# Loading the second pair of tokens ahead of the modulation weights, and moving its statistics and a bias row

## The edit

The load of pair 1's tokens goes out second. VectorE takes their sums before it normalises pair 0, and their moments after it. The low part of the bias row is computed right after the modulation columns are read. `KEEP_WARM`, the filler products after the first turn, goes from two to one.

```diff
-KEEP_WARM = 2
+KEEP_WARM = 1
...
             sp.dma_start(x[:, 0:2, :], xv[:, 0:2, :]).then_inc(x_loaded[0], 16)
+            sp.dma_start(x[:, 2:4, :], xv[:, 2:4, :]).then_inc(x_loaded[1], 16)
             for v in (CA, SA):
                 sp.dma_start(wm[:, v, :, :], wm_in[:, v, :, :]).then_inc(wm_a_loaded[v], 16)
             sp.dma_start(w_kv[:, :, :], w_kv_in).then_inc(w_kv_loaded, 16)
-            sp.dma_start(x[:, 2:4, :], xv[:, 2:4, :]).then_inc(x_loaded[1], 16)
             sp.dma_start(wm[:, GA, :, :], wm_in[:, GA, :, :]).then_inc(wm_ga_loaded, 16)
...
             norm_moments(0, 0)
+            dve.wait_ge(x_loaded[1], 16)
+            norm_sums(0, 1)
             norm_apply(0, 0)
+            norm_moments(0, 1)
             dve.wait_ge(w_kv_loaded, 16)
             w_hi_part(1, slice(0, 2 * D))
             dve.wait_ge(mod_summed, 2)
             nc.vector.tensor_scalar(scale1[:, :], first_mods(CA), 1.0, None, ALU.add).then_inc(mod_a_ready, 1)
             nc.vector.tensor_copy(mod[:, SA, :], first_mods(SA)).then_inc(mod_a_ready, 1)
-            dve.wait_ge(x_loaded[1], 16)
-            norm_stats(0, 1)
+            dve.wait_ge(brow_hi_ready, 1)
+            nc.vector.tensor_tensor(brow_r[32:33, :], brow[32:33, :], brow_r[32:33, :].bitcast(F32), ALU.subtract
+                                    ).then_inc(brow_lo_ready, 1)
             high_hm0(0, 0)
...
             w_lo_part(1, slice(0, 2 * D))
-            dve.wait_ge(brow_hi_ready, 1)
-            nc.vector.tensor_tensor(brow_r[32:33, :], brow[32:33, :], brow_r[32:33, :].bitcast(F32), ALU.subtract
-                                    ).then_inc(brow_lo_ready, 1)
             dve.wait_ge(x_loaded[2], 16)
```

## The program it belongs to

```python
mod = (_silu(L0_c) @ L0_wmod).reshape(L0_c.shape[0], 6, 1, -1)
sa, ca, ga, sb, cb, gb = (mod[:, i] for i in range(6))
ga = (2 * (ga >= 0) - 1) * jnp.maximum(jnp.abs(ga), 0.25)     # gb likewise
h = _layernorm(x) * (1 + ca) + sa
x = x + ga * attn(h)      # Q, K, V = h @ W_in.T + b_in; A = sum over tokens of K / |K| * V
h = _layernorm(x) * (1 + cb) + sb
x = x + gb * ffn(h)       # sigmoid(h @ w1q.T) * (h @ w2q.T) @ w3q.T
```

## The kernel as it stood

| what | value |
|---|---|
| time, median of 3 runs | 84.6 us (84.42 to 84.72) |
| the profiled execution | 84.41 us, span 82.5 us |
| busy: TensorE, VectorE, ScalarE, GpSimd | 93%, 83%, 66%, 17% of the span |
| chain that ended last | TensorE 53%, VectorE 20%, ScalarE 9%, issue 7%, DMA 6% |
| granted clock of TensorE | full in all 40 slices |
| KV weights, from issue to landing | 6.0 us (512 KB) |
| low part of the bias row on VectorE | 0.68 us, at 12.43 us |
| statistics of pair 1 on VectorE | 0.75 us, at 8.80 us |

### One profiled run, no edit

The page is one execution under the profiler, slowest core; times in us unless marked ns, Lnnn a source line. Parts: engine busy times, 40 slices in busy tenths (PEclk is TensorE's granted clock), DMA queues, the critical chain, the costliest instruction groups (busy, mean ns, idle before and its releaser), DMA issues.

```text
span 82.5 us, 1415 instructions
## 1 busy us (share of the span) xinstructions
PE 76.8 (93%) x468; PEld 66.4 (81%) x468; DVE 68.9 (83%) x183; ACT 54.6 (66%) x107; POOL 14.3 (17%) x23
## 2 busy tenths in 40 slices
PE   2999999989999999999999989999999999999940
PEld 2749786577888888988988879988999889999930
DVE  2035999789999889999999999966999999999960
ACT  0613775949999979999999468899956769300000
POOL 4003120528708631000303031200000000000000
PEclk9999999999999999999999999999999999999999
DMA  0899999999900000000000000000000000003351
GB/s 15 140 334 379 431 411 411 420 409 401 404 33 8 0 4 0 0 0 0 8 0 0 0 0 0 0 0 0 8 0 0 0 4 0 0 0 125 135 193 64
DMA packets 3323, 8.95 MB, mean 108 GB/s; under 512 B 370, under 2 KB 754, under 8 KB 3316
## 3 DMA queue, kind: packets, MB, share of 16 engines
q1 hardware_dynamic: 3168, 8.78, 28.4%
q10 hardware_dynamic: 148, 0.07, 0.4%
HBM read 7.81 MB, written 1.05 MB: 107 GB/s over the span
## 4 chain that ended last, share of the span: by engine, by line
PE 53%; DVE 20%; ACT 9%; issue 7%; DMA 6%; POOL 1%; ACTq 0%
PE bank L1038 24%; PE bank L1090 7%; PE bank L843 6%; PE bank L1094 6%; DMA x<-x_in 6%; PE bank L837 4%; PE bank L823 4%; ACT hm L277 3%; DVE w12q L557 3%; ACT kv_in L328 3%; DVE stats L425 3%; ACT sq_junk L332 2%; DVE xn L454 2%; DVE qc L649 2%; DVE x L689 2%
## 5 line engine op out<-in xcount | busy, mean ns | idle before, releaser
L1038 PE MATMUL bank<-hm_hi,w12q 128*128 128x256 f32 (+1 forms) x68 | 16.3, 321 | 0.3 <-ACT hm L277 0.3
L1038 PE MATMUL bank<-hm_lo,w12q 128*128 128x256 f32 (+1 forms) x68 | 15.7, 312 | 0.0
L1038 PEld LDWEIGHTS bank<-hm_hi,w12q 128*128 128x128 f32 x68 | 10.8, 188 | 1.6 <-DVE hm_lo L472 0.5
L777 POOL TENSOR_TENSOR rstd<-var_eps,minus_half 128x2 f32<-128x2 f32 x8 | 6.3, 794 | 31.6 <-DVE var_eps L435 31.6
L1038 PEld LDWEIGHTS bank<-hm_lo,w12q 128*128 128x128 f32 x68 | 11.0, 188 | 0.9
L1090 PE MATMUL bank<-w3q,hid_hi 128*128 128x256 f32 x48 | 10.7, 283 | 0.0
L277 ACT ACTIVATE hm<-bank,mod,scale 128x256 f32<-128x256 f32 x16 | 8.1, 560 | 3.7 <-PE bank L837 3.6
L1094 PE MATMUL bank<-w3q,hid_lo 128*128 128x256 f32 x40 | 9.9, 283 | 0.0
L425 DVE BATCH_NORM_STATS2 stats<-x 128x6 f32<-128x256 f32 x16 | 6.0, 416 | 4.3 <-DMA x<-x_in 4.1
L394 ACT ACTIVATE sig<-bank 128x512 f32<-128x512 f32 (+1 forms) x12 | 7.1, 593 | 3.6 <-PE bank L1038 3.5
L718 DVE TENSOR_TENSOR hid<-bank,sig 128x512 f32<-128x512 f32 (+1 forms) x12 | 8.3, 689 | 1.4 <-ACT sig L394 1.1
(11 more groups left out here) (103 smaller groups left out, 157.8 us busy)
## 6 DMA issues: line engine op xcount, KB each, us to landing
w<-w_in SPq DMA_DIRECT2D x2, 704.0 KB, 9.4
wm<-wm_in SPq DMA_DIRECT2D x3, 256.0 KB, 5.2
wm<-wm_in SPq DMA_DIRECT2D x1, 768.0 KB, 12.0
w<-w_in SPq DMA_DIRECT2D x1, 768.0 KB, 15.0
out<-x SPq DMA_DIRECT2D x3, 256.0 KB, 2.1
x<-x_in SPq DMA_DIRECT2D x2, 256.0 KB, 5.5
w_kv<-w_kv_in SPq DMA_DIRECT2D x1, 512.0 KB, 6.0
x<-x_in SPq DMA_DIRECT2D x1, 512.0 KB, 7.0
```

The costliest lines, as they stand in the source:

```text
L1038: last = nc.tensor.matmul(up_bank[n % 3][m][:, cs], w12q[:, k, c0[m]:c0[m] + P], t[:, k, h * N + cs.start:h * N + cs.stop], start=(i == 0 ...
```

## On the chip

New time over old: 1.0020, so close to no change.

The changed kernel takes 84.75 us (median) against 84.56 us for the kernel before in the same comparison: a ratio of 1.0020, 95% interval 1.0012 to 1.0029, so 0.2% slower. The profiled execution took 84.82 us, with a span of 82.9 us.

What follows compares the result with a forecast made beforehand. The prediction took data, then TensorE, to bound the start. Loads 0.65 us later, less one filler, would start the KV products about 0.2 us later; about 0.15 us would reach the end: 84.75 us, range 84.2 to 85.2.

Steps and rivals of the forecast that it cites:

- the 0.2 us that it named: First pair's KV products on TensorE: start about 0.2 us later, with one filler instead of two already counted.
- the 0.24 us of the filler: TensorE after the first turn: one filler instead of two takes 0.24 us less before the GA products.
- the work moved on VectorE: VectorE sheds 0.75 us of statistics after modulation and 0.68 us of bias work before the third pair's statistics.
- The delay of the loads: Load queue: 256 KB put ahead of CA, SA and the KV weights makes each land 0.65 us later; GA unchanged.
- The start of the CA products: TensorE: CA lands near 6.8 us, so its products start 0.4 to 0.5 us later than 6.33.
- The prediction's way to a faster kernel: CA lands well before 6.33 us, hiding the reordering; earlier statistics save 0.4 us: 84.2 us; over 0.3% faster, chance 0.27.
- The turn: TensorE after the CA and SA products, which end near 8.8 us: ends near 9.45 us instead of 9.02.
- The way into the KV products: TensorE: later products, turn and one filler end near 9.7 us against GA's 9.49, so KV products start 0.2 us later.
- Late KV weights and late modulation weights overlap: Before the first KV products: late KV weights delay the scale about as much as the products are delayed, so both overlap.
- The moved work mostly fills waits: VectorE and ScalarE: shed work and rstd about 0.5 us earlier mostly fill waits; pair 1's turn follows ten KV products.

## Looking back

### Why the prediction was right

**The number, and luck.** The prediction gave 84.75 us, and 84.75 us was measured, against 84.56 for the kernel before. That it fits to the digit is luck. Its sum took the delay of the loads at some 0.44 us where the KV products start (the 0.2 us that it named and the 0.24 us of the filler), and gave back 0.24 us for the filler taken out and about 0.05 us for the work moved on VectorE. Measured, the load order alone costs about 0.38 us, the filler gives nothing that shows, and some 0.2 us come back from elsewhere: two mis-sized terms all but cancel.

**The main cause.** The kernel is 0.2% slower because 256 KB of tokens that are not needed yet were put ahead of weights that are. With that load moved alone, the kernel before takes 85.02 us, 0.45% above itself (interval 0.31 to 0.60%), about 0.0045 x 84.6 = 0.38 us. The other parts of the change together give back about 0.25 of the 0.45% (0.1 to 0.4, by both intervals), some 0.2 us, and 0.20% (0.12 to 0.29%), 0.19 us by the medians, is left.

**The delay of the loads, predicted as 0.65 us: right.** The KV weights were there at 8.79 us instead of 8.15, 0.64 later, and the CA weights landed at 6.85 us instead of about 6.16, 0.69 later (6.8 and 6.15 had been predicted). GA, with as many bytes ahead of it as before, took 6.4 us to land in both traces. Loads of one queue are served in the order of issue here, and 256 KB in 0.64 us are some 410 GB/s. By the Trainium skill's page "DMA: Bandwidth & Descriptors", section "Queues, rings and completion order", descriptors are consumed in ring order on each engine; the shift of both loads agrees. By the fabric ceiling of 435 GB/s in the Trainium skill's page "DMA: Bandwidth & Descriptors", section "Specifications", 256 KB would take an estimated 0.60 us; the trace shows 0.64, and single slices of 0.35 us in its row of transfers read up to 467 GB/s.

**The start of the CA products, predicted 0.4 to 0.5 us later: mis-sized, it was 0.66.** They started at 6.99 us instead of 6.33. Before, the weights were there 0.17 us ahead of silu, for which the products waited; after, the products started 0.14 us behind the landing, for which the prediction had put down nothing. The prediction's way to a faster kernel, that CA lands well before 6.33 us and hides the new order, falls with that: 0.17 us could not hide 0.69.

**The turn (the transposition of pair 0), predicted to end near 9.45 us: right by two errors that cancel.** It ended at 9.45 in the trace. The CA and SA products ended at 9.01 (6.99 + 2.02) where 8.8 had been predicted, but the turn ended 0.44 us behind them, where it had been 0.64 before (9.02 against 8.38).

**The way into the KV products: the step that failed, though the sum came out.** The prediction had the KV products of the first pair start 0.2 us later because turn, filler and GA products end later on TensorE. They did start 0.18 us later (10.59 against 10.41), but the delay came by the operand: the scale-and-shift of the first pair started at 9.55 us instead of 9.12, and hm_hi and hm_lo, the high and the low part of its result, follow it, and the products follow them. hm_lo came at 10.93 instead of 10.51, TensorE's weight load waited 0.35 us for it, and the first ten KV products were through 0.38 us later (13.34 against 12.96, the ends of the 2.70 us from 10.64 and of the 2.31 us from 10.65). So the filler that was taken out saved nothing that shows, where 0.24 us had been put down for it: with two fillers again the changed kernel takes 84.81 us (0.24% above the kernel before, interval 0.11 to 0.38%), its GA products start 0.23 us later, and its first KV products at 10.57 us all the same, 0.16 us behind the first half of hm_hi (0.15 with one filler).

**Late KV weights and late modulation weights overlap: right.** In the changed kernel the turn ends at 9.45 us, w_hi (the high part of the KV weights) on ScalarE at 9.42 (8.79 + 0.63) and the shift column on VectorE at 9.35 (9.20 + 0.15), all just ahead of the scale-and-shift at 9.55. Each is enough by itself: with only the KV weights later the kernel before takes 84.91 us (+0.33%, interval 0.20 to 0.46), and with the modulation products held back 0.8 us by fillers on TensorE (7.15 against 6.33) and every load as it was, 85.01 us (+0.58%, interval 0.35 to 0.81). In the changed kernel's trace the turn ends last, by 0.03 us; which of the two does in a typical execution of the changed kernel stays open. By these two runs, moving only one back would not be enough.

**The moved work mostly fills waits: right for the bias row, open for the statistics.** The bias row's low part put back leaves the changed kernel 0.16% above the kernel before (interval 0.02 to 0.31%), as with the move. Pair 1's rstd, the factor that normalises it, started 1.27 us earlier (8.79 against 10.06; 0.5 had been predicted), but its turn stands behind the KV products of pair 0, so ScalarE waited 1.75 us there instead of 0.94. With filler and bias row measured at nothing, the 0.2 us given back is left to the statistics, against about 0.05 in the prediction; but the statistics were not moved alone. The prediction did not look at hm_hi of pair 0, ahead of which they stood, and there they can cost: in the kernel with only the KV weights late, the chain runs from the scale through 0.66 us of statistics and 0.23 us of moments into hm_hi, and hm_lo starts 1.55 us behind the scale-and-shift. With the load order alone changed, the trace does not show it: hm_lo starts 1.38 us behind the scale-and-shift, just as in the changed kernel. That trace is of that kernel's fastest execution (84.67 us), so where its slower executions lose the 0.2 us is not shown.

**What does not add up.** The two traces differ by 0.41 us at 46 us, the medians by 0.19. The traced execution of before is 0.15 us faster than its median and that of the change 0.07 slower, which accounts for the difference, but what varies between executions was not traced.

### What to carry to other kernels

A load that is moved forward moves the loads that it passes back, so its cost has to be read at the first consumers of those: here 256 KB delayed the modulation weights by 0.69 us and the KV weights by 0.64, and a delay at either place alone cost 0.3 to 0.6% of the time. When work is taken off an engine, ask which operand stands behind it: pair 1's early statistics bought nothing for pair 1, and if they gained anything, it was at pair 0's hm_hi behind them, which one trace here suggests and another does not. Taking out a filler only saves its time if the next operation is otherwise ready, and here the products behind it started some 0.15 us behind the first half of hm_hi, with the filler and without.

### What was not expected of the hardware

Splitting the 512 KB load of the KV weights into two loads of 256 KB around others put the loads behind it back, with the same bytes ahead of them: GA's products could start at 10.45 us instead of 9.49, and pair 1's statistics at 9.72 instead of 8.80. The delay arose at one place: the second half landed at 8.2 us (issued at 2.56, 5.6 us to landing) and pair 1's tokens 1.5 us behind it, at 9.7 (3.04 and 6.7), where the same 256 KB had followed the KV weights by 0.65 us in the kernel before. Meanwhile the queue's rate, 339 and 345 GB/s in the slices around, fell to 222 and 263 GB/s in two slices of 0.35 us from 7.7 us on. The one issue more moved GA's issue by 0.47 us (3.51 against 3.04), but the loads land some 6 us after their issue, and the gap opened between two landings, so the later issue is not shown to be the reason. The cause was not tested.
